# Transposing q, k and the probabilities on VectorE and through DRAM, not on TensorE

## What was changed

Every transpose of q, k and the probabilities leaves TensorE. VectorE turns them in 32x32 blocks into a blocked tile, four stores put the blocks in order in a DRAM scratch (one for each quarter of the partitions), and one load brings the turned matrix back. The scratch holds 4x32x4x192 float32 for q with k, and 4x32x4x128 for the probabilities. Scores and softmax are now of step i-2, the output of step i-3. The copy out of PSUM of the turned q and k goes; the k weight is multiplied in before the turn. The high part of the probabilities is made by VectorE, the low part by GpSimd. All loads and stores of a step stand in one order on SyncE's queue. Pieces of weights are loaded and split in another order, v has four buffers, and three PSUM banks are freed. The tail of the attention is interleaved with the expert weights anew. The diff, cut to its core:

```diff
-SPLITS = [(0, 1, 2), (3, 4, 5), (6, 7), (8, 9)]
+SPLITS = [((0, 8), (0, 9), (1, 0)), ((1, 1), (1, 2), (1, 3)), ((1, 4), (1, 5)), ((1, 6), (1, 7))]
 ...
+LAG = 3
+QW = GRP * 32
+BW = QW + NB * 32
 ...
-        ps_q, ps_kv, ps_tq, ps_tk, ps_s, ps_tp, ps_o, ps_y = banks
+        ps_q, ps_kv, ps_t, ps_s, ps_o, ps_y = banks[:6]
 ...
+            def qk_blocks_out(i):
+                sp.wait_ge(qk_blocked, i * 16 + 32)
+                sp.wait_ge(qk_in, i * 16 + 32)
+                for k in range(4):
+                    sp.dma_start(qk_dram[:, :, k, :].rearrange("j h n -> h j n"), qk_blk[k * 32:(k + 1) * 32, :, :]).then_inc(qk_out, 16)
+
+            def qk_turned_in(m):
+                sp.wait_ge(s_done, m + 2)
+                sp.wait_ge(qk_out, m * 64 + 80)
+                sp.dma_start(qk_T[:, :, :], qk_dram.rearrange("j h i n -> (j h) i n")).then_inc(qk_in, 16)
+
+            def p_blocks_out(m):
+                sp.wait_ge(p_blocked, m * 16 + 48)
+                sp.wait_ge(p_in, m * 16 + 48)
+                for k in range(4):
+                    sp.dma_start(p_dram[:, :, k, :].rearrange("j h n -> h j n"), p_blk[k * 32:(k + 1) * 32, :, :]).then_inc(p_out, 16)
+
+            def p_turned_in(m):
+                sp.wait_ge(p_out, m * 64 + 208)
+                sp.wait_ge(pTlo_set, m + 3)
+                sp.dma_start(p_T[:, :, :], p_dram.rearrange("j h g n -> (j h) g n")).then_inc(p_in, 16)
 ...
+            def iteration(it, first=False, last=False, done_of=None):
+                for s in range(STEPS):
+                    i = it * STEPS + s
+                    if not (first and s == 0):
+                        qk_turned_in(i - 1)
+                    p_blocks_out(i - 2)
 ...
+                        step_loads(it, s)
 ...
+                    p_turned_in(i - 2)
+                    qk_blocks_out(i)
 ...
+            def p_low(m):
+                pool.wait_ge(pThi_set, m + 4)
+                nc.gpsimd.tensor_tensor(pT_lo[:, :, :].rearrange("p b (g s) -> p b g s", g=GRP), turned_p,
+                                        as_fp32(pT_hi[:, :, :]).rearrange("p b (g s) -> p b g s", g=GRP), ALU.subtract).then_inc(pTlo_set, 1)
 ...
 @@ VectorE
+            def block_q(i):
+                dve.wait_ge(qk_out, i * 64 + 16)
+                dve.wait_ge(q_set, i + 2)
+                V.transpose(qk_blk[:, :, 0:QW].rearrange("p j (g t) -> p j g t", g=GRP),
+                            qhat[:, :, :].rearrange("p g (j h) -> p j g h", j=4)).then_inc(qk_blocked, 8)
 ...
+            def p_high(m):
+                dve.wait_ge(p_in, m * 16 + 64)
+                V.tensor_copy(pT_hi[:, :, :].rearrange("p b (g s) -> p b g s", g=GRP), turned_p).then_inc(pThi_set, 1)
 ...
+                for b in range(NB):
+                    last = V.scalar_tensor_tensor(khat[:, b, :], kv[:, b, 0, :], ssk[:, 2, b:b + 1], kw[:, :], ALU.mult, ALU.mult)
+                last.then_inc(k_set, 1)
+
+            def block_k(i):
+                dve.wait_ge(k_set, i + 2)
+                V.transpose(qk_blk[:, :, QW:BW].rearrange("p j (b t) -> p j b t", b=NB),
+                            khat[:, :, :].rearrange("p b (j h) -> p j b h", j=4)).then_inc(qk_blocked, 8)
 ...
+            def block_p(m):
+                dve.wait_ge(p_out, m * 64 + 144)
+                dve.wait_ge(p_set, m + 3)
+                V.transpose(p_blk[:, :, :].rearrange("p j (r t) -> p j r t", r=GRP),
+                            prob[:, :, :].rearrange("p r (j k) -> p j r k", j=4)).then_inc(p_blocked, 16)
 ...
-                    p_low(i - 2)
                     sum_q(i)
-                    k_turned(i - 1)
-                    scale_q(i, s)
-                    o_low(i - 2)
-                    k_sum_v_low(i, s)
-                    row_max(i - 1)
-                    scale_k(i)
-                    normalise(i - 1)
 ...
+                    row_max(i - 2)
+                    p_high(i - LAG)
+                    if s in (6, 7):
+
+                        rows_turned(p, 0, (it // ITS + 1) % 2 * CELLS + it % ITS, 7 - s)
                     if s == 3:
                         ln_stats(it)
                     if s == 4:
                         ln_apply(it)
+                    normalise(i - 2)
+                    block_p(i - 2)
+                    sum_q(i)
+                    o_low(i - LAG)
+                    scale_q(i)
+                    block_q(i)
+                    k_sum_v_low(i, s)
+                    scale_k(i)
+                    block_k(i)
+                    if s == LAG:
+
+                        dve.wait_ge(y_next, it // ITS * 16 + 16)
+                    add_y(i - LAG, (s - LAG) % CELLS)
 ...
 @@ ScalarE, in a step
-                    p_high(i - 2)
+                    softmax(i - 2)
                     q_part(i)
 ...
-                    o_high(i - 2)
-                    q_turned(i - 1)
+                    o_high(i - LAG)
                     kv_part(i, s)
-                    softmax(i - 1)
 ...
 @@ TensorE
-            def turn_p(m):
-                pe.wait_ge(p_set, m + 3)
-                for r in range(GRP):
-                    last = nc.tensor.transpose(ps_tp[:, r * P:(r + 1) * P], prob[:, r, :], ident)
-                last.then_inc(tp_done, 1)
-
-            def weigh_v(m, s):
-                pe.wait_ge(pTlo_set, m + 3)
+            def weigh_v(m, k):
+                pe.wait_ge(pTlo_set, m + 4)
                 for b in range(NB):
-                    k = s % 2
                     last = split_product(ps_o[:, b * GRP * S:(b + 1) * GRP * S], [
                         (v_hi[:, k, b, :], v_lo[:, k, b, :], pT_hi[:, b, :], pT_lo[:, b, :])])
                 last.then_inc(o_done, 1)
 
-            def turn_qk(m, s):
-                for g in range(GRP):
-                    nc.tensor.transpose(ps_tq[:, g * P:(g + 1) * P], qhat[:, s % 2, g, :], ident)
-                for b in range(NB):
-                    last = nc.tensor.transpose(ps_tk[:, b * P:(b + 1) * P], khat[:, b, :], ident)
-                last.then_inc(tqk_done, 1)
-
             def scores(m):
-                pe.wait_ge(qT_set, m + 2)
-                pe.wait_ge(kT_set, m + 2)
+                pe.wait_ge(qk_in, m * 16 + 48)
+                pe.wait_ge(exp_set, m + 3)
                 for r in range(GRP):
-                    b, g = r // 2, r % 2 * 2
-                    last = mm(ps_s[:, r * HD:(r + 1) * HD], qT[:, b, g:g + 2, :].rearrange("p g s -> p (g s)"), kT[:, b, :],
-                              start=True, stop=True)
+                    k = QW + r // 2 * 32
+                    last = mm(ps_s[:, r * HD:(r + 1) * HD], qk_T[:, r, 0:QW], qk_T[:, :, k:k + 32], start=True, stop=True)
                 last.then_inc(s_done, 1)
 
-            def project_o(m, wpar, before_last=None):
-                pe.wait_ge(oTlo_set, m + 3)
+            def project_o(m, wpar):
                 flat = lambda t, h: t[:, h, :, :].rearrange("p b s -> p (b s)")
-                split_product(ps_y[:, :], [(flat(oT_hi, h), flat(oT_lo, h), wo_at(w_hi, wpar, h), wo_at(w_lo, wpar, h))
-                                           for h in range(GRP)], before_last).then_inc(y_done, 1)
+                pe.wait_ge(oThi_set, m + 4)
+                for h in range(GRP):
+                    mm(ps_y[:, :], flat(oT_hi, h), wo_at(w_hi, wpar, h), start=h == 0, stop=False)
+                    mm(ps_y[:, :], flat(oT_hi, h), wo_at(w_lo, wpar, h), start=False, stop=False)
+                pe.wait_ge(oTlo_set, m + 4)
+                for h in range(GRP):
+                    last = mm(ps_y[:, :], flat(oT_lo, h), wo_at(w_hi, wpar, h), start=False, stop=h == GRP - 1)
+                last.then_inc(y_done, 1)
 ...
+                            scores(i - 2)
                             if cell == 0:
                                 pe.wait_ge(w_lo_set, blk * PIECES + 4)
 
                             pe.wait_ge(q_set, i + 1)
-                            project_q(i - 2, kpar, cell, wpar).then_inc(q_done, 1)
+                            project_q(kpar, cell, wpar).then_inc(q_done, 1)
                             if cell == 0:
                                 pe.wait_ge(w_lo_set, blk * PIECES + 6)
 
                             pe.wait_ge(vlo_set, i + 1)
                             pe.wait_ge(k_set, i + 1)
                             project_kv(0, kpar, cell, wpar)
-                            weigh_v(i - 2, s)
-                            if s == 0:
+                            weigh_v(i - LAG, (s + 1) % 4)
+                            project_kv(1, kpar, cell, wpar).then_inc(kv_done, 1)
+                            if s == 5:
 
                                 pe.wait_ge(ctx_lo, it + CELLS)
+                                turn(it, 1)
                             if s == 6:
                                 pe.wait_ge(lat_lo, it + CELLS + 1)
-                            if s == 7:
-                                pe.wait_ge(ctx_lo, it + CELLS + 1)
-                            turn_qk(i - 1, s - 1)
```

(167 more changed lines are left out.)

158 lines of the change are left out of this document (75 added, 83 removed).

## The program it belongs to

```python
x = x + tanh(g_xattn) * attn(layernorm(x), ctx)     # x, ctx: (32, 64, 512) float32
...
kv = concatenate([context, latents], axis=1)        # (32, 128, 512)
q = rms_norm((latents @ Wq) as (b, 32 heads, 64, 128), q_norm_w)
k = rms_norm((kv @ Wk) as (b, 8 heads, 128, 128), k_norm_w)
v = (kv @ Wv) as (b, 8 heads, 128, 128)
probs = softmax(q k^T / sqrt(128))                  # four query heads share one k, v
out = (probs @ v) @ Wo
...
x = x + tanh(g_ffn) * experts(layernorm(x))         # 3 experts, 512 x 512 each, top 2
```

## Baseline

| what | value |
|---|---|
| time, median of 3 (lowest, highest) | 1770.2 us (1769.37, 1770.54) |
| span of the profiled execution | 1768.1 us |
| TensorE busy, share of the span | 98% |
| VectorE, ScalarE, GpSimd busy | 65%, 50%, 37% |
| share of TensorE in the chain that ended last | 96% |
| VectorE in the 450 us from 500 to 950 us | 277.82 us busy |
| one VectorE pass over 128x512 in that steady part | about 0.69 us, 0.54 us where it touches no PSUM |
| one exponential of 128x128 on ScalarE, four in a step | 0.37 us |
| DMA queue of the loads | 88528 packets, 114.07 MB, 21.2% of 16 engines |

### One profiled run, no edit

One profiled execution on the slowest core, in us unless ns is written; L12 is line 12 of the kernel. 1 busy time (PEld: TensorE's weight loads), 2 busy tenths in 40 slices (PEclk: granted clock), 3 DMA queues, 4 the chain that ended last, 5 costly groups with the idle time before them and its releaser, 6 DMA issues.

```text
span 1768.1 us, 30942 instructions
## 1 busy us (share of the span) xinstructions
PE 1732.8 (98%) x10690; PEld 1545.3 (87%) x10690; DVE 1144.4 (65%) x2460; ACT 889.0 (50%) x2667; POOL 657.1 (37%) x621
## 2 busy tenths in 40 slices
PE   6999999999999999999999999999999997999998
PEld 5999999999999999899999999999999995888886
DVE  6666666666666666666666666666656568787786
ACT  5555555555555555555555555555555554222231
POOL 6444444444444444444444444444444442000000
PEclk9999999999999999999999999999999998999999
DMA  5222222222132222121322222222121222011000
GB/s 178 82 56 71 59 71 59 71 60 72 60 119 59 71 59 72 46 71 57 119 60 71 59 71 59 72 60 71 60 71 59 71 66 84 1 48 34 14 24 24
DMA packets 88569, 114.61 MB, mean 65 GB/s; under 512 B 8528, under 2 KB 41808, under 8 KB 88528
## 3 DMA queue, kind: packets, MB, share of 16 engines
q1 hardware_dynamic: 88528, 114.07, 21.2%
HBM read 107.75 MB, written 6.29 MB: 65 GB/s over the span
## 4 chain that ended last, share of the span: by engine, by line
PE 96%; DVE 3%; DMA 1%; issue 0%; ACT 0%; POOL 0%; DVEq 0%; SPq 0%; ACTq 0%; POOLq 0%
PE bank L846 27%; PE bank L844 27%; PE bank L845 27%; PE bank L900 6%; PE bank L877 3%; PE bank L890 3%; PE bank L892 2%; PE bank L851 1%; DVE work L684 1%; PE bank L975 0%; DMA y<-in_x 0%; DVE rows L629 0%; DMA raw<-in_L_ffn_w 0%; DVE kvt_lo L691 0%; DVE kvt_lo L543 0%
## 5 line engine op out<-in xcount | busy, mean ns | idle before, releaser
L844 PE MATMUL bank<-w_hi,kvt_hi 128*128 128x256 f32 (+1 forms) x1536 | 510.4, 332 | 3.6 <-DVE kvt_lo L543 1.9
L846 PE MATMUL bank<-w_hi,kvt_lo 128*128 128x256 f32 (+1 forms) x1536 | 491.0, 320 | 0.0
L845 PE MATMUL bank<-w_lo,kvt_hi 128*128 128x256 f32 (+1 forms) x1536 | 489.4, 319 | 0.0
L344 POOL TENSOR_TENSOR w_lo<-raw,w_hi 128x512 fp32r<-128x512 f32 x330 | 416.9, 1291 | 5.3 <-ACT w_hi L388 5.3
L339 POOL TENSOR_TENSOR ssq<-ssq,half 128x4 f32<-128x4 f32 x128 | 129.3, 1010 | 715.9 <-DVE ssq L564 715.8
L844 PEld LDWEIGHTS bank<-w_hi,kvt_hi 128*128 128x128 f32 x1536 | 291.4, 190 | 25.3 <-issue 4.3
L845 PEld LDWEIGHTS bank<-w_lo,kvt_hi 128*128 128x128 f32 x1536 | 291.4, 190 | 21.0
L846 PEld LDWEIGHTS bank<-w_hi,kvt_lo 128*128 128x128 f32 x1536 | 290.6, 189 | 20.4
L419 ACT ACTIVATE work<-bank,nmax 128x128 f32<-128x128 f32 x516 | 183.2, 366 | 147.4 <-DVE nmax L590 147.4
L396 ACT ACTIVATE parts<-bank 128x512 fp32r<-128x512 f32 x130 | 78.0, 600 | 333.7 <-PE bank L877 333.7
L844 PE MATMUL bank<-w_hi,parts 128*128 128x512 f32 x520 | 217.5, 418 | 5.7 <-DVE parts L573 5.7
(11 more groups left out here) (145 smaller groups left out, 3285.7 us busy)
## 6 DMA issues: line engine op xcount, KB each, us to landing
raw<-in_L_xattn_Wq SPq DMA_DIRECT2D x128, 256.0 KB, 2.9
raw<-in_L_xattn_Wo SPq DMA_DIRECT2D x128, 256.0 KB, 2.7
raw<-in_L_xattn_Wk SPq DMA_DIRECT2D x64, 128.0 KB, 2.3
raw<-in_L_xattn_Wv SPq DMA_DIRECT2D x64, 128.0 KB, 2.4
raw<-in_L_ffn_w SPq DMA_DIRECT2D x22, 256.0 KB, 2.8
y<-in_x SPq DMA_DIRECT2D x4, 1024.0 KB, 5.1
rows<-in_x SPq DMA_DIRECT2D x16, 256.0 KB, 3.1
rows<-in_ctx SPq DMA_DIRECT2D x16, 256.0 KB, 3.5
```

Source lines behind the costliest of these rows:

```text
L344: nc.gpsimd.tensor_tensor(w_piece(w_lo, par, j), raw[:, j % RING, :], as_fp32(w_piece(w_hi, par, j)), ALU.subtract).then_inc(w_lo_set, 1)
L844: mm(out, a_hi_, b_hi_, start=k == 0, stop=False)
L845: mm(out, a_hi_, b_lo_, start=False, stop=False)
L846: last = mm(out, a_lo_, b_hi_, start=False, stop=k == n - 1)
```

## A guess before measuring

TensorE, 98% busy, was taken to bound the kernel; a VectorE loop of 8.8 us plus 1 to 2 us queueing, against TensorE's 10.3, made 10.7 us a step likeliest, hence 1705 us, range 1635 to 1850 us.

## On the chip

The edit cost 3.9% of the run time.

The changed kernel took 1837.9 us (1834.5 to 1842.3, four runs) against 1769.8 us for the kernel before (1769.3 to 1770.5, four runs). The ratio is 1.0388, 95% interval [1.0372, 1.0404]: 68 us slower.

What follows compares the result with a forecast made beforehand.

Steps and rivals of the forecast that it cites:

- its transposes cost 0.93 us a step: TensorE, each of 128 steps: transposes of the probabilities take 0.35 us, those of q and k 0.58 us.
- the predicted saving: TensorE: removing 0.93 us of transposes from each of 128 steps gives 119 us, if everything else keeps up.
- the floor of 10.3 us a step: The step TensorE would want without its transposes: 10.3 us, for a kernel floor near 1650 us.
- Transfers that collide and cost the gain: DMA queue: ten more transfers a step and weight loads ahead of the probabilities' load add 1 to 2 us.
- The likeliest step of 10.7 us: Whole step: 10.7 us likeliest, some 60 to 70 us less over the run, partly paid back at the ends.
- the strongest way to the other side: DMA engines: small packets land each store and load 1.5 us later, loop 12 us, kernel about 1860 us; slower 0.37.
- The predicted loop through the transfers: VectorE, stores, load, back to VectorE: about 8.8 us on an idle queue, 10 to 11 us when loaded.
- The packets: DMA queue: ten more transfers a step carry about 2,048 small packets, three times as many as before.
- The sum for the loop: Normalising 0.87 us, turn 0.6, four issues at 0.37, last store 2.0, load 2.9 plus its issue, copy 0.55: about 8.8.
- VectorE's work was forecast at 8.4 us a step: VectorE: work rises from 7 to about 8.4 us a step, with some of its stalls reaching TensorE.
- the predicted 1705: Whole kernel: 1705 us, range 1635 to 1850 us; chances faster 0.6, within 0.2% 0.03, slower 0.37.

## Looking back

### Why the prediction was wrong

**The main cause.** The change is slower because it put GpSimd into VectorE's path twice over. GpSimd's weight pieces (it subtracts to get the low parts of the next weights) now stand ahead of its power for q (it raises q's sums of squares to a power), on which VectorE's scaling of q waits; and GpSimd's passes over SBUF now run at the same time as two instructions of VectorE, the normalising of the probabilities and the addition of epsilon to q's sums, and hold them up. With just these two undone (the power ahead of the weight pieces, and the two VectorE operands in PSUM), everything else of the change in place, the kernel took 1742.5 us instead of 1837.9, and beat the kernel before (1769.3 in the same session) by 1.4%.

**TensorE bounds the kernel, and its transposes cost 0.93 us a step: right.** From 500 to 1400 us TensorE was busy 898.3 of 900 us before, 11.19 us for each step of 11.21. In the run with both undone it was busy 10.34 us a step. The difference of 0.85 us is the predicted saving within a tenth, and the floor of 10.3 us a step was sound. The changed kernel never came near it: 11.59 us a step, TensorE busy 822.66 of 900 us.

**Transfers that collide and cost the gain: wrongly placed.** The likeliest step of 10.7 us allowed 1 to 2 us for a loaded queue, and the strongest way to the other side was each transfer landing 1.5 us later. The load of the probabilities landed in 3.6 us instead of 2.9, the stores in 1.8 to 1.9 us instead of 2.0, and the DMA share was 53.9%. In the changed kernel VectorE waited for that load 28.2 us in 900. With all ten transfers of a step left out, the kernel still took 1781.4 us, more than before the change. The predicted loop through the transfers exists, and its 10 to 11 us were about right: with GpSimd's two hindrances undone the step was 10.85 us, with waits that lead back to the load. In the changed kernel it was not what made the step 11.59 us long. That the time came out near the price named for the other side (1860 us) is luck: the mechanism was another. The packets were overestimated too: 185,760 more over 128 steps are 1,451 a step, not 2,048.

**The step that failed: VectorE's loop priced by its own passes.** The sum for the loop (normalising 0.87, turn 0.6, stores, load, copy) took every duration from the kernel before, where GpSimd did not overlap them, and it left GpSimd's stage out altogether.

- The stretch. VectorE's addition of epsilon to 128x4 numbers had a median of 0.17 us before and 0.999 us after; normalising took 0.69 us in every step before, and after it 0.96 us on average from 500 to 1400 us and up to 1.80. Together that is 1.1 us a step. The epsilon ends when GpSimd's pass ends (889.77 and 889.74 us in one plain step). With one operand of each in PSUM they took 0.16 and 0.69 us in every step. VectorE's work was forecast at 8.4 us a step; it was 9.2 (714.31 us over 900/11.594 steps), and 8.1 with the operands in PSUM (643.79 over 900/11.345). The Trainium skill, "SBUF — State Buffer", section "Who interferes with whom", has the rule: a VectorE instruction in a two-port mode (tensor_scalar can be one), or with two SBUF inputs while GpSimd's instruction reads SBUF, contends with GpSimd for a shared port pair, and whichever comes second waits until the first is done. The trace agrees: a tensor_scalar from SBUF to SBUF (170 ns alone, up to 1292) and a tensor_tensor with two SBUF inputs (691 ns, up to 1801) were stretched, and neither was with its operand in PSUM (at most 164 and 694 ns).
- GpSimd's stage. From the high part of the probabilities to VectorE's scaling of q lie GpSimd's low part (1.27 us), two weight pieces (2.67 us) and the power (1.01 us), in one queue, with short waits about 5.9 to 6.4 us; VectorE's remaining pieces up to the next high part (4.7 to 5 us) close a loop of 10.6 to 11.3 us in plain steps, and most of those with layernorm, new rows or waits for the load are longer. The code shows this in GpSimd's order within a step, which the shortened diff does not print: low part, two weight pieces, power for q, where the kernel before had the power first.
- Why each remedy alone gave less. There are two loops of nearly one length. One is GpSimd's, just told. The other goes from the high part through normalising, turn, stores and load back to the high part, and holds the stretched normalising pass. With the operands in PSUM alone (1802.1 us) the first loop stayed, and VectorE's wait for the power rose from 42 to 92 us. With the power ahead alone (1793.9 us) the second stayed, and its wait for the load rose from 28 to 87.5 us. Together they gave 95 us, more than the sum of 36 and 44.

**The ends.** Of the 64 us between the two profiled runs 49 are in the steps, 2.5 ahead of them and 13 after the last. The 13 us are there with the transfers left out as well (326.8 us behind the last scaling of q, against 327.1 with them and 314.0 before the change). One more step of lag to drain, with little to hide it, is a likely reason. A lower clock is another: from the last scaling of q to 1560 us TensorE's granted clock was 0.72 on average, against 0.81 from there to 1500 us before, by an estimate from these two at most 7 us of full speed more lost. No run isolates either. With both hindrances undone 329.8 us stood behind the last scaling; this, and 10.85 us a step instead of the forecast 10.7, is why that run stayed 37 us above the predicted 1705.

**What three turns cost.** They took 0.71, 0.71 and 0.45 us on VectorE, near the 0.6 estimated. Without them the kernel took 1761.7 us, so 76 us hang on them in this order of work, about 0.6 us a step of their 1.87. The rest did not come back because VectorE's wait for GpSimd's power grew, from 42 to 128 us in 900.

### What to carry to other kernels

A pass moved from a full engine to idle ones is not priced by its length and the receiver's busy share: write down the loop of waits from one step to the next through every in-order queue, GpSimd's small scalars included, and keep what another engine waits for ahead of bulk work in that queue. Durations read from a trace hold only for the neighbours they had there; before VectorE and GpSimd are made to overlap, ask which VectorE instructions take two inputs from SBUF or are a tensor_scalar from SBUF to SBUF, and whether a free PSUM bank can hold one operand. When one remedy returns less than it should, look at which wait grew: here a second loop of equal length took over, and only both remedies showed what each was worth.

### What the runs showed of the hardware that was not expected

In proportion, the smallest instruction was stretched most: an addition on 128x4 float32 took 0.17 us alone and up to 1.29 us beside GpSimd passes of 1.28 to 1.30 us (medians), and the same addition read from PSUM took 0.160 to 0.164 us in all 128 steps beside the same passes. The three 32x32 turns, also from SBUF to SBUF, showed none of it: 712 ns on average for the two of 128x512 and 446 ns for that of 128x256, in every version that held them. Stores of 64 KB in packets of 512 bytes from 32 partitions landed in 1.8 us and four of them were issued in 1.76 us, so the issues of one group take as long as its flight. TensorE's granted clock was 1.00 from 500 to 1400 us before and 0.99 after; from 837 to 840 us, behind a wait of TensorE of 1.88 us that ended at 835.66 us, it was 0.50, the lower of its two levels (1.2 instead of 2.4 GHz), and over 837 to 850 us 0.87. With TensorE busy 822.66 of these 900 us, the 0.01 lost is small beside the 77 us in which it stood idle.
